# Gated attention of a four-layer network: rows weighted two steps ahead, routing one step sooner, DRAM rows for each group

## The chip, the cores and the metric

The kernel runs on one core of a Trainium2 chip. The metric is the device time of one execution in microseconds (us); the runs shown are three, and their median counts. TensorE does the matrix products, VectorE, ScalarE and GpSimd the elementwise work, and SP issues the DMAs.

## The reference, cut to what matters

Four layers of cross attention and feed-forward parts act on 128 sequences of 64 tokens with 128 features, so 8192 rows. The change touches the feed-forward part of the first layer alone, a causal attention whose projections are mixtures of 16 experts (64 features a head):

```python
rw = _gating(hidden_states, sim_matrix, gates)         # softmax over the experts that pass, 16 weights a token
q = einsum('bte,bted->btd', rw, einsum('btc,ecd->bted', hidden_states, q_proj))   # k and v alike
scores = where(causal, einsum('bqd,bkd->bqk', q, k) * scale, -inf)
attn = einsum('bqk,bkd->bqd', softmax(scores), v)
mixed = attn[:, :, None, :] * rw[..., None]
return einsum('bted,edc->btc', mixed, o_proj)
```

`_gating` normalises each token, takes logits against `sim_matrix`, keeps the positive ones, falls back to the two best experts where none is positive, and takes a softmax over what is kept.

## The kernel before

`gated_attention` works through n = 16 groups of 512 tokens (TG = 4 tiles of 128). Each engine has its own instruction list, in program order; they meet at semaphores. The loop body holds two groups (u = 0, 1), and each group has eight steps s, one for each pair of experts. While group g goes through attention, group g+1 is projected and group g+2 is normed and routed.

TensorE's list for one group g: `turn(g+2)` (L2146, transposes of the normed tokens); in step s `project(g+1, s)` (L2170 queries and keys, L2173 values, for the two experts of pair s); in step 0 `values(g)` (L2182); in steps 0 and 1 `back(g-1, 2)` and `back(g-1, 3)` (L2214, output projection); in step 1 `router(g+2)` (L2152, the logits) and `scores(g)` (L2190); in step 3 `turn_probs(g)` (L2196); in step 4 `attend(g)` (L2204); in step 5 `turn_gates(g+2)` (L2160); in steps 6 and 7 `back(g, 0)` and `back(g, 1)`.

VectorE multiplies the tokens of a group by the weights of an expert pair: `weight(g, p)` (L2391) writes one of four buffers `hw[p % 4]`, from which `project(g, p)` reads. It waits for its row DMA (`wide_in`) and for the project that used the buffer four pairs ago (`pair_done`). Its other work: `mask(g)` (L2401 and the reduction L2404) behind the scores, `normalise(g)` (L2408, L2410) behind ScalarE's exponentials, `mix(g, i)` (L2397) behind attend, `add(g-1)` (L2415), the eleven small parts of `routing(g+2)` (L2326 to L2384, a chain in which nearly each operation waits for the one before by the semaphore `link`), and the norm of group g+3 (`take_moments`, `scale`, L310). ScalarE evacuates PSUM and takes exponentials; in its list `gate_exp(g+2)` (L2268, behind part 8 of the routing) stands ahead of `take_probs(g)` (L2292), for which attend waits.

SP writes a group's 16 rows of weights to DRAM (`rows_out`, L2081, behind ScalarE's copy of the gates, L2272) and reads each row back, spread over all 128 partitions (`spread_wide`, L2088, 512 KB, one for each pair) or over 64 of them (`spread_split`, L2096, 256 KB, for the mix). Two DRAM buffers alternate between groups, and `rows_out` waits until the splits of the group two before have landed.

Of the kernel before, what the change touches and what calls it, by code (L numbers as in the profile page):

```python
# [5 lines left out]
FP = mybir.dt.float32  # L6
# [6 lines left out]
P = 128  # L13
# [4 lines left out]
GT = TG * P  # L18
HP = 8
DH = 64  # L20
NE0 = 16
# [8 lines left out]
def bc(ap, axis, n):  # L30

    shape = list(ap.shape)
    shape.insert(axis, n)
    return ap.unsqueeze(axis).broadcast_to(shape)


class Chip:
# [8 lines left out]
    def sem(self, name):  # L46
        s = self.nc.alloc_semaphore(name=name)
        self.own.append(s)
        return s
# [317 lines left out]
def need(eng, sem, v):  # L367

    if not isinstance(v, int) or v > 0:
        eng.wait_ge(sem, v)  # L370
# [1652 lines left out]
def by_twos_and_two(eng, n, body):  # L2023

    body(0)
    if n > 3:
        with eng.Fori(1, n - 2) as it:
            body(it)
    for it in range(max(n - 2, 1), n):
        body(it)  # L2030


def gated_attention(c, d):
# [4 lines left out]
    nc = c.nc  # L2038
    V, A, T, G = nc.vector, nc.scalar, nc.tensor, nc.gpsimd
    n = c.ngroup  # L2040
    NP, NW, NHW, NM = NE0 // 2, 4, 4, 4
# [3 lines left out]
    wide, split = [w([2, GT]) for _ in range(NW)], [w([2, GT]) for _ in range(NM)]  # L2045
# [3 lines left out]
    rwT, rw = [w([GT]) for _ in range(2)], [w([TG, NE0]) for _ in range(2)]  # L2049
# [4 lines left out]
    ps_q, ps_v = [c.ps[:, i, :] for i in range(2)], [c.ps[:, 2 + i, :] for i in range(2)]  # L2054
    ps_s, ps_m, ps_a, acc = (c.ps[:, 4 + i, :] for i in range(4))
    dup = c.w["dup"]
    rows = [nc.dram_tensor(f"gate_rows{i}", [NE0, GT], FP).ap() for i in range(2)]
    norm = Norm(c, "f0_ln", hn)
    sem = lambda s: c.sem("f0_" + s)
    ht_full, ht_out, r_ready, r_read, n2_ready, rn_ready, gexp, rw_ready, link, wt_full, wt_out, rows_in = (  # L2060
        sem(s) for s in ("ht_full", "ht_out", "r", "r_read", "n2", "rn", "gexp", "rw", "link", "wt_full", "wt_out", "rows"))
    wide_in, split_in = [sem(f"wide{i}") for i in range(NW)], sem("split")
# [6 lines left out]
    def left(g):  # L2069

        return not isinstance(g, int) or 0 <= g < n

    with nc.Block() as block:
        @block.sync
        def _(sp):
            def rows_out(g, u):

                sp.wait_ge(wt_out, g + 1)
                if not (isinstance(g, int) and g < 2):
                    sp.wait_ge(split_in, (g - 1) * NM * 32)  # L2080
                sp.dma_start(rows[u], rwT[u][0:NE0, :]).then_inc(rows_in, 16)  # L2081
                sp.wait_ge(rows_in, g * 16 + 16)

            def spread_wide(g, u, p):

                if not (isinstance(g, int) and g == 0 and p < NW):
                    sp.wait_ge(hw_ready, g * NP + (p - NW + 1) if p >= NW else g * NP - (NW - 1 - p))
                sp.dma_start(wide[p % NW], rows[u][2 * p:2 * p + 2, :].unsqueeze(0).broadcast_to((P, 2, GT))).then_inc(wide_in[p % NW], 16)  # L2088

            def spread_split(g, u, i):  # L2090

                if not (isinstance(g, int) and g == 0):
                    sp.wait_ge(mixed_ready, g * NM - (NM - 1 - i))
                for e in range(2):
                    src = rows[u].rearrange("(j e) k -> e j k", e=2)[e:e + 1, 2 * i:2 * i + 2, :]
                    sp.dma_start(split[i][e * DH:(e + 1) * DH, :, :], src.broadcast_to((DH, 2, GT))).then_inc(split_in, 16)  # L2096

            rows_out(0, 0)
            for p in range(NP):
                spread_wide(0, 0, p)  # L2100
            rows_out(1, 1)
            for p in range(NW):
                spread_wide(1, 1, p)

            def body(it):
                for u in range(2):
                    g = it * 2 + u
                    sp.wait_ge(qk_out, g + 1)
                    sp.dma_start(kT[0:DH, :], qk[DH:P, :]).then_inc(k_in, 16)
                    for p in range(NW, NP):  # L2110
                        if left(g + 1):
                            spread_wide(g + 1, 1 - u, p)
                        if p == NW + 1:
                            for i in range(NM):
                                spread_split(g, u, i)
                    if left(g + 2):
                        rows_out(g + 2, u)
                        for p in range(NW):
                            spread_wide(g + 2, u, p)

            by_twos_and_two(sp, n // 2, body)
# [19 lines left out]
        def _(te):  # L2141
# [7 lines left out]
            def router(g, u):  # L2149
                te.wait_ge(ht_out, g + 1)  # L2150
                for t in range(TG):
                    last = T.matmul(ps_m[:, t * NE0:(t + 1) * NE0], hT[u][:, t * P:(t + 1) * P], c.w["l0f_sim"][:, :],  # L2152
                                    start=True, stop=True)
                last.then_inc(r_ready, 1)
# [22 lines left out]
            def values(g):  # L2177

                te.wait_ge(v2_out, g + 1)
                need(te, pt_out, g)  # L2180
                for t in range(TG):
                    last = T.matmul(ps_s[:, t * P:(t + 1) * P], v2[:, t * P:(t + 1) * P], dup[:, :], start=True, stop=True)  # L2182
                last.then_inc(vd_full, 1)
# [41 lines left out]
            def body(it):  # L2225
                for u in range(2):
                    g = it * 2 + u
                    for s in range(NP):
                        if s == 0 and left(g + 2):
                            turn(g + 2)  # L2230
                        if left(g + 1):
                            project(g + 1, 1 - u, s)
                        if s == 0:
                            values(g)
                        if s < 2 and left(g - 1):
                            back(g - 1, 2 + s)
                        if s == 1:
                            if left(g + 2):
                                router(g + 2, u)
                            scores(g)  # L2240
                        if s == 3:
                            turn_probs(g)
                        if s == 4:
                            attend(g)
                        if s == 5 and left(g + 2):
                            turn_gates(g + 2, u)
                        if s >= 6:
                            back(g, s - 6)
# [66 lines left out]
        def _(ve):  # L2315
# [70 lines left out]
            def weight(g, u, p):  # L2386

                ve.wait_ge(wide_in[p % NW], (g * (NP // NW) + (p // NW + 1)) * 16)
                if not (isinstance(g, int) and g == 0 and p < NHW):
                    ve.wait_ge(pair_done, g * NP + p - NHW + 1 if p >= NHW else g * NP - (NHW - 1 - p))  # L2390
                V.tensor_tensor(hw[p % NHW], bc(hT[u], 1, 2), wide[p % NW], ALU.mult).then_inc(hw_ready, 1)  # L2391

            def mix(g, i):
                if i == 0:
                    ve.wait_ge(at_ready, g + 1)
                    ve.wait_ge(split_in, (g + 1) * NM * 32)
                V.tensor_tensor(mixed[i], bc(ps_a, 1, 2), split[i], ALU.mult).then_inc(mixed_ready, 1)  # L2397
# [29 lines left out]
            norm.vector(ve, 2)  # L2427
            for p in range(2, NP):
                weight(0, 0, p)
            weight(1, 1, 0)  # L2430

            def body(it):
                for u in range(2):
                    g = it * 2 + u
                    for s in range(NP):
                        if s >= 5:
                            mix(g, s - 5)
                        if s == 0 and left(g - 1):
                            mix(g - 1, 3)
                        if s == 2:  # L2440
                            mask(g)
                        if s == 3:
                            normalise(g)
                        if s < NP - 1 and left(g + 1):
                            weight(g + 1, 1 - u, s + 1)
                        if s == NP - 1 and left(g + 2):
                            weight(g + 2, u, 0)
                        if s == 2 and left(g - 1):
                            add(g - 1)
                        if 2 <= s <= 4 and left(g + 2):  # L2450
                            for part in ((0, 1, 2, 3), (4, 5, 6, 7, 8), (9, 10))[s - 2]:
                                routing(g + 2, u, part)
                        if s == 5 and left(g + 3):
                            ve.wait_ge(n2_ready, g * TG + 3 * TG)
                            norm.take_moments(ve, g + 3)
                        if s == 6 and left(g + 3):
                            norm.scale(ve, g + 3)
# [129 lines left out]
```

## Time and profile before

| what | value |
|---|---|
| median of 3 runs (lowest to highest) | 3279.08 us (3277.92 to 3280.07) |
| profiled execution, its span | 3276.91 us, 3275.1 us |
| TensorE matmul busy in the span | 3015.4 us (92%) |
| TensorE weight loads | 2295.4 us (70%) |
| VectorE, ScalarE, GpSimd busy | 2212.9 (68%), 1564.1 (48%), 1206.4 us (37%) |

The gated attention runs from about 410 to 1045 us of the span. Busy shares are taken over all layers; what a change in this part does is read from this part's own stretch. In rows of instructions in order of time the columns are start, length, engine, line, operation, output and input, shapes and count; in brackets stands the engine's idle time before it and what ended it.

### The profile page before, as it was taken

The numbers are of one execution on the slowest core, as the hardware profiler recorded it, in microseconds if no ns is written. First come the engines' busy times: TensorE is split into PE (matmuls) and PEld (weight loads), VectorE is DVE, ScalarE is ACT, GpSimd is POOL, SyncE is SP. The second block draws the span as 40 slices with busy tenths as digits, with TensorE's granted clock in tenths as the row PEclk, the third lists the DMA queues.
The fourth block names the chain that finished last, engine by engine and source line by source line (L and its number), as shares of the span: only waits on it lengthen the run. The fifth ranks groups of instructions, "written<-read, shape, count | busy, mean of one in ns | idle before, by whom it ended". The sixth has DMA issues, their size and how long they took to land. (4 is left out here: it accounts for less than half of the span.)

```text
span 3275.1 us, 90989 instructions
## 1 busy us (share of the span) xinstructions
PE 3015.4 (92%) x35250; PEld 2295.4 (70%) x35250; DVE 2212.9 (68%) x6060; ACT 1564.1 (48%) x2876; POOL 1206.4 (37%) x1408
## 2 busy tenths in 40 slices
PE   3999879999997999969997999999988999999978
PEld 2888735555555788846766888888876888888864
DVE  3677656566664555568776777777767777777755
ACT  1777611111112677636664333333335666666646
POOL 3666410000001766565441000000005766766643
PEclk8999989999998999979998999999999999999989
DMA  5000046665562000011111333333320000000001
GB/s 156 12 10 10 4 132 191 184 176 159 168 193 64 12 10 10 3 47 24 26 24 51 103 102 103 102 102 101 104 81 9 9 9 10 10 7 10 10 1 52
DMA packets 109623, 212.02 MB, mean 65 GB/s; under 512 B 18736, under 2 KB 28912, under 8 KB 108944
## 3 DMA queue, kind: packets, MB, share of 16 engines
q1 hardware_dynamic: 105232, 200.32, 21.0%
q10 hardware_dynamic: 4224, 9.59, 1.0%
q8 instruction: 91, 1.49, 0.2%
q14 instruction: 76, 0.62, 0.1%
HBM read 198.31 MB, written 5.77 MB: 62 GB/s over the span
## 5 line engine op out<-in xcount | busy, mean ns | idle before, releaser
L348 PE MATMUL ps<-parts 128*128 128x512 f32 (+2 forms) x1568 | 640.7, 409 | 46.4 <-DVE parts L953 27.6
L349 PE MATMUL ps<-parts 128*128 128x512 f32 (+2 forms) x1568 | 565.8, 361 | 0.0
L350 PE MATMUL ps<-parts 128*128 128x512 f32 (+2 forms) x1568 | 563.0, 359 | 0.0
L318 POOL TENSOR_TENSOR rstd<-mv,eps 128x4 f32<-128x4 f32 x112 | 23.8, 213 | 1223.4 <-DVE mv L301 1223.4
L348 PEld LDWEIGHTS ps<-parts 128*128 128x128 f32 (+1 forms) x1568 | 299.1, 191 | 184.9 <-ACT work L804 99.8
L1852 ACT ACTIVATE work<-ps 128x512 f32<-128x512 f32 x272 | 162.5, 597 | 453.5 <-PE ps L350 453.4
L549 POOL TENSOR_TENSOR work<-work 128x512 f32<-128x512 f32 x256 | 267.0, 1043 | 194.5 <-DVE work L923 192.6
L350 PEld LDWEIGHTS ps<-parts 128*128 128x128 f32 (+1 forms) x1568 | 298.9, 191 | 46.1
L349 PEld LDWEIGHTS ps<-parts 128*128 128x128 f32 (+1 forms) x1568 | 300.9, 192 | 13.5
L1818 PEld LDWEIGHTS ps<-early,work 128*128 128x128 f32 x2176 | 281.7, 191 | 29.8 <-DVE work L1909 11.4
L1818 PE MATMUL ps<-early,work 128*128 128x128 f32 x2176 | 289.4, 276 | 8.2 <-DVE x L2016 8.1
L1899 DVE TENSOR_TENSOR work<-work,ps 128x512 f32<-128x512 f32 x272 | 185.8, 683 | 134.2 <-PE ps L1818 120.9
L921 DVE TENSOR_REDUCE work<-work 128x8 f32<-128x512 f32 (+1 forms) x256 | 174.9, 683 | 143.5 <-ACT work L821 143.5
L2170 PE MATMUL ps<-work,early 128*128 128x512 f32 x512 | 249.4, 610 | 12.1 <-DVE work L2391 12.1
L903 DVE SCALAR_TENSOR_TENSOR ps<-ps,work 128x512 f32<-128x512 f32 x192 | 133.9, 697 | 164.6 <-PE ps L660 155.4
L804 ACT ACTIVATE work<-ps 128x512 f32<-128x512 f32 x256 | 152.8, 597 | 173.7 <-PE ps L350 170.7
L863 ACT ACTIVATE work<-ps 128x512 f32<-128x512 f32 x256 | 152.9, 597 | 133.7 <-PE ps L672 132.6
L907 DVE TENSOR_REDUCE work<-ps 128x8 f32<-128x512 f32 x256 | 176.5, 689 | 51.6 <-PE ps L660 45.0
L672 PE MATMUL ps<-work 64*64 64x64 f32 x8192 | 179.1, 225 | 20.1 <-ACT work L854 19.8
L821 ACT ACTIVATE work<-work 128x512 f32<-128x512 f32 (+1 forms) x256 | 161.9, 632 | 54.1 <-DVE work L915 52.1
L1909 DVE TENSOR_TENSOR work<-work 128x512 f32<-128x512 f32 x256 | 177.2, 692 | 15.2 <-DMA work<-expert_rows 2.6
L672 PEld LDWEIGHTS ps<-work 64*64 64x64 f32 x8192 | 145.5, 135 | 55.8 <-issue 33.6
(311 smaller groups left out, 6205.4 us busy)
## 6 DMA issues: line engine op xcount, KB each, us to landing
work<-gate_rows SPq DMA_DIRECT2D x128, 512.0 KB, 5.5
work<-expert_rows SPq DMA_DIRECT2D x512, 128.0 KB, 2.9
work<-gate_rows SPq DMA_DIRECT2D x128, 256.0 KB, 7.7
work<-in_ctxT SPq DMA_DIRECT2D x72, 192.0 KB, 2.4
out<-x SPq DMA_DIRECT2D x16, 256.0 KB, 2.3
work<-work SPq DMA_DIRECT2D x224, 16.0 KB
work<-work SPq DMA_DIRECT2D x16, 128.0 KB, 2.7
early<-in_l0f_w ACTq DMA_DIRECT2D x1, 1536.0 KB, 11.9
```

What stands on the lines that cost most here:

```text
L348: T.matmul(out, lh, rh, start=True, stop=False)
L349: T.matmul(out, lh, rl, start=False, stop=False)
L350: return T.matmul(out, ll, rh, start=False, stop=True)
L549: G.tensor_tensor(pn[t % 2], pr[t % 2][:, :, 0:S], bc(rec[t % 2], 2, S), ALU.mult).then_inc(p_ready, 1)
L672: last = T.matmul(ps_o[e * DH:e * DH + DH, b, j, :], vp[t % 2][rows, e, j, :], ptT[rows, j, b * S:b * S + S], start=True, stop=True)
L907: V.tensor_reduce(mx[t % 2], ps_s, AX.X, ALU.max).then_inc(max_ready, 1)
L921: V.tensor_reduce(den[t % 2], pr[t % 2], AX.X, ALU.add).then_inc(sum_ready, 1)
L1818: last = T.matmul(acc[:, t * D:(t + 1) * D], aT[b][:, t * P:(t + 1) * P], c.w["l2f_d"][:, j, :], start=(j == 0 and t == 0), stop=(j == NB ...
L1852: A.activation(sg[b], ps_g[b], ACT.Silu).then_inc(silu_ready, 1)
L1899: out = V.tensor_tensor(aT[b], sg[b], ps_u[b], ALU.mult)
L1909: V.tensor_tensor(aT[b], aT[b], wb[j % WR], ALU.mult).then_inc(a_ready, 1)
L2170: T.matmul(ps_q[u], c.w["l0f_w"][:, at:at + P], hw[p % NHW][:, e, :], start=(p == 0 and e == 0), stop=(p == NP - 1 and e == 1))
```

## The change

Rows are weighted two pairs ahead and not one; `weight` moves ahead of `mask` and `normalise` in a step. `router(g+2)` moves from step 1 to step 0, the routing on VectorE from steps 2 to 4 to steps 1 to 3, `turn_gates(g+2)` from step 5 to step 4. The two DRAM buffers become one tensor with 16 rows for each group, addressed by the group's number, and the wait for the splits of an earlier group goes. ScalarE's and GpSimd's lists are unchanged.

```diff
-    rows = [nc.dram_tensor(f"gate_rows{i}", [NE0, GT], FP).ap() for i in range(2)]
+    rows = nc.dram_tensor("gate_rows", [n * NE0, GT], FP).ap()
...
                 sp.wait_ge(wt_out, g + 1)
-                if not (isinstance(g, int) and g < 2):
-                    sp.wait_ge(split_in, (g - 1) * NM * 32)
-                sp.dma_start(rows[u], rwT[u][0:NE0, :]).then_inc(rows_in, 16)
+                sp.dma_start(rows[bass.ds(g * NE0, NE0), :], rwT[u][0:NE0, :]).then_inc(rows_in, 16)
...
-                sp.dma_start(wide[p % NW], rows[u][2 * p:2 * p + 2, :].unsqueeze(0).broadcast_to((P, 2, GT))).then_inc(wide_in[p % NW], 16)
+                sp.dma_start(wide[p % NW], rows[bass.ds(g * NE0 + 2 * p, 2), :].unsqueeze(0).broadcast_to((P, 2, GT))).then_inc(wide_in[p % NW], 16)
...
-                    src = rows[u].rearrange("(j e) k -> e j k", e=2)[e:e + 1, 2 * i:2 * i + 2, :]
+                    src = rows[bass.ds(g * NE0 + 4 * i, 4), :].rearrange("(j e) k -> e j k", e=2)[e:e + 1, :, :]
...
                         if s == 0:
                             values(g)
+                            if left(g + 2):
+                                router(g + 2, u)
                         if s < 2 and left(g - 1):
                             back(g - 1, 2 + s)
                         if s == 1:
-                            if left(g + 2):
-                                router(g + 2, u)
                             scores(g)
...
-                        if s == 5 and left(g + 2):
+                        if s == 4 and left(g + 2):
                             turn_gates(g + 2, u)
...
-            weight(1, 1, 0)
+            weight(1, 1, 0), weight(1, 1, 1)
...
                             mix(g - 1, 3)
+                        if s < NP - 2 and left(g + 1):
+                            weight(g + 1, 1 - u, s + 2)
+                        if s >= NP - 2 and left(g + 2):
+                            weight(g + 2, u, s - NP + 2)
                         if s == 2:
                             mask(g)
                         if s == 3:
                             normalise(g)
-                        if s < NP - 1 and left(g + 1):
-                            weight(g + 1, 1 - u, s + 1)
-                        if s == NP - 1 and left(g + 2):
-                            weight(g + 2, u, 0)
                         if s == 2 and left(g - 1):
                             add(g - 1)
-                        if 2 <= s <= 4 and left(g + 2):
-                            for part in ((0, 1, 2, 3), (4, 5, 6, 7, 8), (9, 10))[s - 2]:
+                        if 1 <= s <= 3 and left(g + 2):
+                            for part in ((0, 1, 2, 3), (4, 5, 6, 7, 8), (9, 10))[s - 1]:
                                 routing(g + 2, u, part)
```

## Rows read from the trace of the kernel before

**Rows 1.** A stretch of 20 us: busy of PE, PEld, DVE, ACT, POOL; clock, DMA.

```profile
660.00:680.00 20.00, 19.05 (x77) 7.81 (x73) 17.17 (x51) 2.18 (x8) 1.21 (x2) 1.00 0.29 85
```

**Rows 2.** Waits, 430 to 1010 us: total us, times, longest us.

```profile
DVE work L2401 <- PE ps L2190: 162.8, 15, 11.3
...
PE ps L2196 <- DVE work L2410: 3.6, 13, 0.3
```

**Rows 3.** TensorE in order of time, one group.

```profile
644.92 0.60 PE L2146 MATMUL ps<-ident,work 128*128 128x128 f32 x4
...
656.57 1.16 PE L2190 MATMUL ps<-work 64*128 64x128 f32 x8
...
662.49 1.08 PE L2173 MATMUL ps<-work,early 128*64 128x512 f32 x4
663.85 0.66 PE L2196 MATMUL ps<-ident,work 128*128 128x128 f32 x4 [0.28 <-DVE work L2410]
664.98 1.98 PE L2170 MATMUL ps<-work,early 128*128 128x512 f32 x4 [0.48 <-DVE work L2391]
666.90 1.08 PE L2173 MATMUL ps<-work,early 128*64 128x512 f32 x4
668.17 1.15 PE L2204 MATMUL ps<-work 128*128 128x128 f32 x8 [0.20 <-ACT work L2292]
669.16 1.88 PE L2170 MATMUL ps<-work,early 128*128 128x512 f32 x4
...
671.99 0.60 PE L2160 MATMUL ps<-ident,work 128*16 128x128 f32 x4
...
681.85 0.60 PE L2146 MATMUL ps<-ident,work 128*128 128x128 f32 x4
```

**Rows 4.** TensorE in order of time, group 14, which has no routing.

```profile
993.35 1.08 PE L2173 MATMUL ps<-work,early 128*64 128x512 f32 x4
994.36 0.66 PE L2196 MATMUL ps<-ident,work 128*128 128x128 f32 x4
994.85 1.88 PE L2170 MATMUL ps<-work,early 128*128 128x512 f32 x4
...
1001.49 1.98 PE L2170 MATMUL ps<-work,early 128*128 128x512 f32 x4
```

**Rows 5.** VectorE in order of time, the same group as rows 3.

```profile
657.76 0.69 DVE L2401 SCALAR_TENSOR_TENSOR work<-ps,causal 128x512 f32<-128x512 f32 x1 [11.10 <-PE ps L2190]
...
659.09 1.22 DVE L2391 TENSOR_TENSOR work<-work 128x1024 f32<-128x1024 f32 x1
...
660.22 0.74 DVE L2415 SCALAR_TENSOR_TENSOR x<-ps,tg,x 128x512 f32 x1
...
660.88 0.21 DVE L2326 TENSOR_TENSOR work<-ps,work 128x64 f32<-128x64 f32 x1
...
662.89 0.17 DVE L2408 RECIPROCAL work<-work 128x4 f32<-128x4 f32 x1
...
664.84 0.22 DVE L2350 SCALAR_TENSOR_TENSOR work<-work 128x64 f32<-128x64 f32 x1
...
667.18 1.22 DVE L2391 TENSOR_TENSOR work<-work 128x1024 f32<-128x1024 f32 x1
...
668.32 0.22 DVE L2377 TENSOR_TENSOR work<-work 128x64 f32<-128x64 f32 x1
```

**Rows 6.** SP and VectorE in order of time; last, wide reads' landing times.

```profile
673.33 0.32 SPq L2081 DMA_DIRECT2D gate_rows<-work  x1
674.99 1.75 SPq L2088 DMA_DIRECT2D work<-gate_rows  x4
675.17 1.11 DVE L310 TENSOR_SCALAR work<-x,mv,rstd 128x128 f32 x4
679.46 1.23 DVE L2391 TENSOR_TENSOR work<-work 128x1024 f32<-128x1024 f32 x1 [2.04 <-DMA work<-gate_rows]
DMA to landing us min/median/max: 3.2/5.5/13.0
```

## The prediction

> **What bounds the kernel now.** I read first the table of 20 us stretches of the stage that the change touches: in 660 to 680 us TensorE is busy 19.05 of 20.00 us at a granted clock of 1.00, VectorE 17.17, and no DMA share over 0.29 [rows 1]. So a group costs what TensorE's list costs, plus its stalls. One group of 512 tokens runs from one turn (L2146) to the next: 681.85 - 644.92 = 36.93 us [rows 3]. Second, the waits by line: VectorE stands 162.8 us in 15 groups in front of the mask (L2401), up to 11.3 us a time, waiting for the scores; and TensorE waits for the normalised probabilities (L2410) in 13 groups [rows 2]. Third, the instructions in order of time. The reader is to compare start-to-start times of TensorE in a stalled group [rows 3] with group 14, which has no routing and does not stall [rows 4]:
> - project's second half to the transposes of the probabilities: 663.85 - 662.49 = 1.36, in group 14 994.36 - 993.35 = 1.01: stall 0.35, ended by L2410.
> - those transposes to the next project: 664.98 - 663.85 = 1.13, in group 14 994.85 - 994.36 = 0.49: stall 0.64, ended by a weighting (L2391).
> - that project runs 1.98 instead of 1.88 [rows 3, 4]: 0.10, its weights being late.
> - to attend: 668.17 - 666.90 = 1.27 for 1.01: stall 0.26, ended by ScalarE's copy L2292.
> In all 1.35 us a group; without them 35.58. Fourth, VectorE between scores and normalise [rows 5], and the path from the gates to the first weighting of the later group [rows 6].
>
> **What the change does, part by part.**
>
> *The weightings two steps ahead.* VectorE's work is the same; the order differs. Today there stand behind the mask, in the order of the rows: weighting 3 (659.09 to 660.22, 1.13), the residual add (0.66), routing parts 0 to 3 (660.88 to 662.89, 2.01), normalise, weighting 4, routing parts 4 to 8 (664.84 to 667.18, 2.34), weighting 5 (667.18 to 668.32, 1.14) [rows 5]. In the new list weighting 3 and 4 and parts 0 to 3 come ahead of the mask, into the 11.10 us in which VectorE idles there [rows 5]; they need 2 x 1.14 + 2.01 = 4.3 us, and the routing matmuls, one step sooner on TensorE, come early enough for parts 0 to 3. If that cover were gone, the mask and with it the scores' whole chain would be late by what exceeds it. With weighting 4 done before the mask, the 0.64 and the 0.10 go.
>
> *What is late next.* Behind the mask there now stand the add (0.66), parts 4 to 8 (2.34) and weighting 5 (1.14): 4.14 us, where 1.13 + 0.66 + 2.01 = 3.80 us stood. Normalise therefore comes not sooner but 0.34 us later, and the stall ahead of the transposes grows from 0.35 to 0.69. This is the step that keeps the gain small: the list ahead of the mask lost two weightings and four parts, but the one behind it took as much from later steps. An adjacency no row shows is the mask's reduction followed directly by the add; each operation there costs its slot (0.66 for the add), so I take 4.14; it could be lower by 0.13, the short step by which L2350's chain ends without a dependent, or higher by one more dependent step of 0.25 for each of two places (2.34 us over 10 operations is 0.23 each).
>
> *Attend.* L2292 waits on ScalarE behind the routing's exponential, which waits for part 8. Part 8 now ends ahead of normalise, so the copy follows the transposes at once and has project 4 (2.8 us) as cover. The 0.26 go; if the cover were gone they would stay.
>
> *Routing one step sooner on TensorE.* The router's small matmuls move between values and back, the gates' transposes (L2160) from behind project 5 to behind attend. Nothing is added, but neighbours change. Project 6 now follows project 5 directly, as in group 14, where that project runs 1.98 instead of 1.88 (1001.49 against 994.85) [rows 4]: 0.10. The scores, with 64 rows of the array, now follow back and not the 16-column router; for this no row stands, its bounds are 0 and the same 0.10, and I take 0.10, since it is again a load for another shape of the array that can't be hidden. Together 0.20.
> The Trainium skill, "TensorE: Matmul & The Clock Gate", section "Step-by-step: what each phase is for", says that the engine pulls a weight load ahead of running matmuls whenever it goes to the background buffer. By that rule both neighbours would cost nothing; the row of 1.98 at 1001.49, with no late operand, speaks against it [rows 4].
>
> *DRAM rows for each group.* The two row buffers become one tensor with a register in the address. One wait goes from SP, for splits of an earlier group; SP was not held there, it was held by the gates' copy, so nothing is won. Every DMA of the loop keeps its size and count: per group one write of the rows, eight wide and eight split reads. Address arithmetic per DMA is not seen before for these; its bounds are 0 and one more issue time (four wide ones take 1.75 us together [rows 6], 0.44 each). I take 0 in the sum, because of the cover in the next paragraph.
>
> *The gates, the DMAs and the norm of a later group.* The gates' transposes today start 27.07 us into the group, the row write follows 1.34 us behind, the wide reads 1.66 us behind that, and the first weighting of the later group 4.47 us behind these, having waited 2.04 us for its DMA [rows 3, 6]. In the new order they start at about 27.07 - 1.35 + 0.69 + 0.10 - 2.83 (project 5, from 669.16 to 671.99 [rows 3], now behind them) = 23.7 us. So the first weighting starts at 23.7 + 1.34 + 1.66 + 4.47 = 31.2 us, and ends at 32.3. It now stands on VectorE ahead of the scaling of group g+3 (L310, 1.11 us [rows 6]), which so ends at 33.4 us; behind it wait the next turn, at 36.5, and two mixes that are needed later still. Cover 3.1 us; past it, every us is one us of every group. The wide and split reads of the loop ask for the same bytes and start sooner, so they are not pressed.
>
> **Sum.** Per group -1.35 + 0.69 + 0.20 = -0.46 us; 36.93 becomes 36.47. Groups 1 to 13 stall (13 times in rows 2); group 0 has no add and less stall, yet normalise isn't late in it either, and I count it as one more: 14 x 0.46 = 6.4 us. Groups 14 and 15 have no routing ahead and change nothing, nor does the start: the one weighting that moves ahead of the loop follows the same neighbour as before. The profiled execution took 3276.91 us (span 3275.1 and 1.8 around it); 3276.91 - 6.4 = 3270.5. The median of the runs stands 2.17 above the profiled one, so 3272.7.
> By the skill's rule above, without the 0.20, the sum would be 14 x 0.66 = 9.2 us.
>
> **Rivals.**
> 1. *The change of neighbours is free.* Gain 14 x 0.66 = 9.2 us: 3269.9 us. For it: the scores' switch has no row; against it: 1.98 at 1001.49 [rows 4]. This is the rule named above. Chance 0.15.
> 2. *All stalls go.* If normalise came 0.69 us sooner than I say, the transposes would never wait: 14 x 1.15 = 16 us, 3263. For it: VectorE idles 11 us in front of the mask and could do more there. Against: nothing that stands behind the mask in the new list is moved ahead of it. Chance 0.07.
> 3. *Gain and loss cancel.* If VectorE needs 0.46 us more between mask and normalise than 4.14 (two dependent steps of 0.25 more), the stall before the transposes is 1.15 and nothing is left: 3279. It is also what is seen if the change does not take effect as ordered. For it: no row shows the new neighbours there. Against: every single slot has a row [rows 5]. Chance 0.16.
> 4. *Slower: the norm behind a weighting that waits for DRAM.* Place: VectorE, the first weighting of g+2 ahead of the scaling of g+3. Its cover of 3.1 us decides: a first wide read that lands 4.47 + 3.1 = 7.6 us behind its issue, or later, holds TensorE's turn. Reads took 3.2 to 13.0 us to land, median 5.5 [rows 6]; at 13.0 it costs 5.4 us in 13 groups, 70 us less the 6.4: 3343; at 8.6 us, 13 less 6.4: 3286. For it: the longest landing. Against: it is the first of its burst, the DMA engines are idle for most of the stretch before it (share 0.29 over 20 us [rows 1]), and the 4.47 of the row already holds whatever was queued. Chance 0.07.
> The forecast keeps 0.55.
>
> **How the numbers follow.** A measurement of this kernel can tell a difference of about 0.2%, 6.56 us, from none: the line is at 3272.5, right beside the forecast. The forecast's own range is 3270 to 3276 (4.14 lower by 0.13 or higher by 0.25 in each of 14 groups: -1.8 and +3.5). It gives 0.25 to faster and 0.30 to within; rival 1 gives 0.14 to faster and 0.01 to within, rival 2 0.07 to faster, rival 3 0.16 to within, rival 4 0.07 to slower. Faster 0.46, within 0.47, slower 0.07. The range of 8 in 10 leaves out rival 2 and 4 and takes in 1 and 3: 3266 to 3279.5.
>
> **What would show it.** In the changed profile a steady group's period is 36.4 to 36.6; the transposes L2196 start 0.6 to 0.8 us behind the project before them, ended by normalise; the project and attend behind them start without idle; the idle in front of the mask is about 4 us with weightings and routing ahead of it; the first weighting of the later group starts some 31 us into the group, having waited for its DMA, and no turn waits for the scaling. A turn with idle ended by L310, a mask later than 1.2 us behind the scores, or a period at 36.9 or over proves me wrong; a period under 36.2 too.

## The result, and the profile after

| | before | changed |
|---|---|---|
| median of 12 runs (lowest to highest) | 3279.95 us (3277.92 to 3282.61) | 3274.08 us (3271.14 to 3280.68) |
| profiled execution, its span | 3276.91, 3275.1 us | 3274.11, 3271.5 us |
| period of a steady group | 36.92 us | 36.42 us |

The ratio is 0.9984, 95% interval 0.9976 to 0.9991: 5.9 us less by the medians, where 6.4 was forecast. Line numbers behind the row buffers are two lower in the changed kernel (turn is L2144, project L2168 and L2171, the transposes of the probabilities L2194, normalise L2406 and L2408, weighting L2389).

TensorE of the changed kernel in order of time, one steady group, to be read beside [rows 3]:

```profile
684.30 0.60 PE L2144 MATMUL ps<-ident,work 128*128 128x128 f32 x4
...
688.56 0.96 PE L2150 MATMUL ps<-l0f_sim,work 128*128 128x16 f32 x8
689.37 2.03 PE L2212 MATMUL ps<-early,work 128*128 128x128 f32 x16
691.24 1.88 PE L2168 MATMUL ps<-work,early 128*128 128x512 f32 x4
...
701.96 1.08 PE L2171 MATMUL ps<-work,early 128*64 128x512 f32 x4
703.64 0.66 PE L2194 MATMUL ps<-ident,work 128*128 128x128 f32 x4 [0.60 <-DVE work L2408]
704.13 1.88 PE L2168 MATMUL ps<-work,early 128*128 128x512 f32 x4
705.95 1.08 PE L2171 MATMUL ps<-work,early 128*64 128x512 f32 x4
706.96 1.16 PE L2202 MATMUL ps<-work 128*128 128x128 f32 x8
707.95 0.60 PE L2158 MATMUL ps<-ident,work 128*16 128x128 f32 x4
...
711.21 1.98 PE L2168 MATMUL ps<-work,early 128*128 128x512 f32 x4
...
720.73 0.60 PE L2144 MATMUL ps<-ident,work 128*128 128x128 f32 x4
```

Three of the four stalls are gone: the project behind the transposes starts 0.49 us after them (1.13 before) and runs 1.88, attend follows after 1.01 (1.27 before). The one ahead of the transposes has grown: 703.64 - 701.96 = 1.68 us where an unstalled group takes 1.01 [rows 4], so 0.67 against 0.35. Project 6, at 711.21, runs 1.98 behind project 5. The router (688.56) now stands ahead of a block of back, which takes 691.24 - 689.37 = 1.87 us to the next start. In the kernel before that block stood behind values and took 1.79, and the router stood ahead of the scores (at 656.57 [rows 3]):

```profile
649.18 1.95 PE L2214 MATMUL ps<-early,work 128*128 128x128 f32 x16
650.97 1.88 PE L2170 MATMUL ps<-work,early 128*128 128x512 f32 x4
...
655.67 0.96 PE L2152 MATMUL ps<-l0f_sim,work 128*128 128x16 f32 x8
```

(In these rows 128\*128 is the part of the array that the loaded weights fill, 128x16 the operand that streams past.) VectorE of the changed kernel in the same group, beside [rows 5]:

```profile
689.68 0.23 DVE L2324 TENSOR_TENSOR work<-ps,work 128x64 f32<-128x64 f32 x1 [3.19 <-PE ps L2150]
691.75 1.23 DVE L2389 TENSOR_TENSOR work<-work 128x1024 f32<-128x1024 f32 x1
697.23 0.69 DVE L2399 SCALAR_TENSOR_TENSOR work<-ps,causal 128x512 f32<-128x512 f32 x1 [4.26 <-PE ps L2188]
...
698.56 0.74 DVE L2413 SCALAR_TENSOR_TENSOR x<-ps,tg,x 128x512 f32 x1
699.22 0.21 DVE L2348 SCALAR_TENSOR_TENSOR work<-work 128x64 f32<-128x64 f32 x1
701.55 1.22 DVE L2389 TENSOR_TENSOR work<-work 128x1024 f32<-128x1024 f32 x1
702.69 0.17 DVE L2406 RECIPROCAL work<-work 128x4 f32<-128x4 f32 x1
...
715.40 1.23 DVE L2389 TENSOR_TENSOR work<-work 128x1024 f32<-128x1024 f32 x1 [2.48 <-DMA work<-gate_rows]
716.54 1.11 DVE L310 TENSOR_SCALAR work<-x,mv,rstd 128x128 f32 x4
```

Parts 0 to 3 (689.68) and weighting 4 (691.75) now lie ahead of the mask, whose idle time fell from 11.10 to 4.26 us. From the add to normalise it is 702.69 - 698.56 = 4.13 us. The first weighting of the later group starts 31.1 us into the group, the scaling behind it ends at 717.65, and the next turn comes 3.08 us after that.

The stage, from its first turn to the next layer's first product, shows the gain by itself. First the kernel before, then the changed one:

```profile
1046.26 0.77 PE L348 MATMUL ps<-parts 96*128 96x512 f32 x1 [10.11 <-DVE parts L953]
```

```profile
417.05 1.12 PE L2144 MATMUL ps<-ident,work 128*128 128x128 f32 x4 [5.82 <-DVE work L310]
...
1043.86 0.76 PE L348 MATMUL ps<-parts 96*128 96x512 f32 x1 [10.11 <-DVE parts L953]
```

Before, the first turn stands at 412.52, so the stage takes 633.74 us; now it takes 626.81, 6.93 less. Yet the two spans differ by 3.6 us only: the changed kernel's profiled execution reached the stage 4.53 us later, and was 1.2 us shorter behind it. The last experiment looks at the late start.

### The profile page after: what moved, and what is told of

The parts are those of the page before. It is cut to its first block and busy times, and to the rows that moved or that the text cites. A ratio compares the mean times of both kernels' runs of the same rounds, so it can differ in the third digit from the quotient of the medians.

```text
span 3271.5 us, 91297 instructions
## 1 busy us (share of the span) xinstructions
PE 3015.5 (92%) x35250; PEld 2297.8 (70%) x35250; DVE 2213.1 (68%) x6060; ACT 1565.4 (48%) x2876; POOL 1207.5 (37%) x1408
## 5 line engine op out<-in xcount | busy, mean ns | idle before, releaser
L2168 PE MATMUL ps<-work,early 128*128 128x512 f32 x512 | 249.9, 611 | 6.4 <-DVE work L2389 6.4
L2389 DVE TENSOR_TENSOR work<-work 128x1024 f32<-128x1024 f32 x128 | 154.5, 1218 | 55.7 <-DMA work<-gate_rows 50.6
```

The costliest lines, as they stand in the source:

```text
L2168: T.matmul(ps_q[u], c.w["l0f_w"][:, at:at + P], hw[p % NHW][:, e, :], start=(p == 0 and e == 0), stop=(p == NP - 1 and e == 1))
```

## The experiments

The theory: the gain is VectorE's order alone, namely the weightings taken out of the way of normalise's successors; the routing's parts behind the mask cost 0.34 us, two new neighbours on TensorE 0.20. The main rival: the sooner routing, with the DMAs that follow it, is what gives the gain. All ratios are to runs of the kernel before taken beside them, and the period is the time from turn to turn in the profile.

| kernel | median us | ratio (95% interval) | period us |
|---|---|---|---|
| rows alone | 3281.65 | 1.0003 (0.9994 to 1.0012) | 36.91 |
| weightings alone | 3264.59 | 0.9956 (0.9943 to 0.9970) | 35.91 |
| routing alone | 3283.28 | 1.0010 (1.0001 to 1.0019) | 37.17 |
| changed, parts 0 to 8 in step 1 | 3266.42 | 0.9955 (0.9941 to 0.9968) | 35.76 |
| no stall, no new neighbour | 3262.73 | 0.9951 (0.9938 to 0.9964) | 35.57 |
| changed, gates in step 5 | 3275.42 | 0.9986 (0.9977 to 0.9995) | 36.33 |
| changed, gates in step 6 | 3326.40 | 1.0147 (1.0131 to 1.0164) | 40.4 to 41.5, one 39.3 |
| that, scaling first | 3295.99 | 1.0048 (1.0033 to 1.0062) | 37.2 to 38.1 |

**Rows alone.** The hunks of `rows`, `rows_out`, `spread_wide` and `spread_split`, nothing else.

> The kernel before with only the DRAM rows changed: one tensor with 16 rows for each group, addressed by the group's number, no wait for earlier splits. Theory (the gain lies in VectorE's order alone): a steady group keeps its period of 36.92 us, ratio to before 1.000. Rival (the removed wait or the fresh rows bring the DMAs sooner and that is the gain): the first wide read of a group is issued sooner than 29.6 us into the group and the period falls toward 36.42 us, ratio 0.998. If the address arithmetic costs, the four wide issues take more than 1.75 us together.

Neither the period nor the time moves, and the first wide reads go out 30.2 us into the group (615.50 to 645.73), not sooner than before (30.1). The address arithmetic is seen: SP's issues of four wide reads take 2.04 us in this kernel, where they took 1.75 [rows 6].

```profile
645.73 2.04 SPq L2086 DMA_DIRECT2D work<-gate_rows  x4
```

That is 0.07 us a wide read, and the eight split reads take 6.26 us for 5.18, 0.14 each; all of it is hidden. The rival that the rows themselves bring a gain falls.

**Weightings alone.**

```diff
-            weight(1, 1, 0)
+            weight(1, 1, 0), weight(1, 1, 1)
...
+                        if s < NP - 2 and left(g + 1):
+                            weight(g + 1, 1 - u, s + 2)
+                        if s >= NP - 2 and left(g + 2):
+                            weight(g + 2, u, s - NP + 2)
                         if s == 2:
                             mask(g)
```

(The two old calls of `weight` behind normalise go.)

> The kernel before with only the weightings two pairs ahead; routing, its matmuls and the DRAM rows as before. Theory: the stalls of 0.64 and 0.10 us at the project behind the transposes go, attend's 0.26 goes too since the routing's part 8 ends 1.1 us sooner, the stall of 0.35 ahead of the transposes stays, and no neighbours change on TensorE: period 36.92 - 1.00 = 35.92 us, 14 us in all, ratio 0.9957, more than the whole change. One thing can take some back: the scaling of group g+3 now stands behind a weighting whose rows come no sooner, and ends at about the time of the next turn, 0 to 0.3 us late. Rival (the sooner routing is what makes the weightings' lead possible): the turn waits for the scaling by 0.5 us or more and the period is 36.4 us or over.

The period is 35.91, 1.01 less than before: twice the gain of the whole change. TensorE, then VectorE in order of time:

```profile
643.67 0.60 PE L2146 MATMUL ps<-ident,work 128*128 128x128 f32 x4
...
661.24 1.08 PE L2173 MATMUL ps<-work,early 128*64 128x512 f32 x4
662.58 0.66 PE L2196 MATMUL ps<-ident,work 128*128 128x128 f32 x4 [0.27 <-DVE work L2410]
663.07 1.88 PE L2170 MATMUL ps<-work,early 128*128 128x512 f32 x4
...
679.57 0.60 PE L2146 MATMUL ps<-ident,work 128*128 128x128 f32 x4
```

```profile
676.99 1.23 DVE L2391 TENSOR_TENSOR work<-work 128x1024 f32<-128x1024 f32 x1 [5.14 <-DMA work<-gate_rows]
678.13 1.11 DVE L310 TENSOR_SCALAR work<-x,mv,rstd 128x128 f32 x4
```

The transposes still start 1.34 us behind the project where 1.01 is unstalled; the other stalls are gone. The weighting that waits for DRAM now waits 5.14 us and the scaling ends at 679.24, 0.33 us ahead of the turn: without the sooner routing the cover is nearly used up, but not exceeded. The rival falls: the lead of the weightings needs no sooner routing.

**Routing alone.** The hunks of `router`, `turn_gates` and the routing's parts, without the weightings and the rows.

> The kernel before with only the routing one step sooner (router in step 0, parts in steps 1 to 3, gates' transposes in step 4); weightings one ahead and DRAM rows as before. Theory: normalise comes 0.34 us later, its stall is 0.69 us; the stalls of 0.64 and 0.10 us stay, attend's 0.26 goes, the neighbours cost 0.10 to 0.20: period 36.92 + 0.34 - 0.26 + 0.1 to 0.2 = 37.1 to 37.2 us, ratio 1.001. Rival (the sooner routing brings the gain): period 36.4 to 36.6 us, ratio 0.998.

Slower: 37.17, with the stall ahead of the transposes at 0.67 and the next one as before:

```profile
668.58 1.08 PE L2173 MATMUL ps<-work,early 128*64 128x512 f32 x4
670.26 0.66 PE L2196 MATMUL ps<-ident,work 128*128 128x128 f32 x4 [0.60 <-DVE work L2410]
671.39 1.98 PE L2170 MATMUL ps<-work,early 128*128 128x512 f32 x4 [0.48 <-DVE work L2391]
```

So the change is one part that saves 1.01 us and one that by itself costs 0.25; together they save 0.50 and not 0.76, because attend's 0.26 goes with either (attend starts 1.01 us behind the project in both) and is counted once.

**Parts 0 to 8 ahead of the mask.**

```diff
-                            for part in ((0, 1, 2, 3), (4, 5, 6, 7, 8), (9, 10))[s - 1]:
+                            for part in ((0, 1, 2, 3, 4, 5, 6, 7, 8), (), (9, 10))[s - 1]:
```

> The changed kernel with routing parts 0 to 8 all in step 1, ahead of the mask, and only parts 9 and 10 behind normalise. Theory (parts 4 to 8, 2.34 us between mask and normalise, are what keeps the stall of 0.66 us ahead of the transposes): parts 0 to 8 fit into the idle time in front of the mask (4 us), the stall goes to 0 and the period from 36.42 to 35.76 us: 15 to 16 us below the kernel before, ratio 0.995. Rival (ScalarE's exponentials set normalise, or the mask gets late behind the longer list): the transposes keep 0.3 us or more of their stall, period 36.1 us or over.

The remaining stall goes: the transposes follow after 1.01. TensorE, then VectorE:

```profile
644.14 0.60 PE L2144 MATMUL ps<-ident,work 128*128 128x128 f32 x4
...
661.80 1.08 PE L2171 MATMUL ps<-work,early 128*64 128x512 f32 x4
662.81 0.66 PE L2194 MATMUL ps<-ident,work 128*128 128x128 f32 x4
...
679.90 0.60 PE L2144 MATMUL ps<-ident,work 128*128 128x128 f32 x4
```

```profile
657.07 0.69 DVE L2399 SCALAR_TENSOR_TENSOR work<-ps,causal 128x512 f32<-128x512 f32 x1 [1.88 <-PE ps L2188]
...
660.20 0.18 DVE L2406 RECIPROCAL work<-work 128x4 f32<-128x4 f32 x1
```

Normalise starts 3.13 us behind the mask where it took 5.46 in the changed kernel (697.23 to 702.69); the difference, 2.33, is the length of parts 4 to 8 [rows 5]. They were the rest of the stall. The idle time in front of the mask falls to 1.88 us and the mask is not late: it starts 1.19 us behind the start of the scores, as in the kernel before (656.57 [rows 3] to 657.76 [rows 5]).

**No stall, no new neighbour.** Weightings alone, and:

```diff
-                            for part in ((0, 1, 2, 3), (4, 5, 6, 7, 8), (9, 10))[s - 2]:
+                            for part in ((), (0, 1, 2, 3, 4, 5, 6, 7, 8), (9, 10))[s - 2]:
...
                     probs(g)
+                    take_probs(g)
                     if left(g + 2):
                         gate_exp(g + 2)
-                    take_probs(g)
-                    if left(g + 2):
                         take_gates(g + 2, u)
...
+                        if s == 6 and left(g + 3):
+                            norm.scale(ve, g + 3)
                         if s >= NP - 2 and left(g + 2):
```

(The old call of `norm.scale` goes.)

> The kernel before with weightings two pairs ahead, TensorE's list as before, and three moves: routing parts 0 to 8 all behind normalise, ScalarE's copy for attend ahead of the routing's exponential, the scaling of group g+3 ahead of the weighting that waits for DRAM rows. Theory (period = TensorE's list + stalls, and 0.20 us of the changed kernel's period are its new neighbours on TensorE): no stall is left and no neighbour changes, period 36.92 - 1.35 = 35.57 us, 18 to 19 us below before, ratio 0.9943, 0.19 us a group less than with parts 0 to 8 ahead of the mask. Rival (the neighbours are not what the 0.20 us is, or the later routing stalls the gates' transposes): period 35.76 us or more.

TensorE in order of time:

```profile
643.27 0.60 PE L2146 MATMUL ps<-ident,work 128*128 128x128 f32 x4
...
660.83 1.08 PE L2173 MATMUL ps<-work,early 128*64 128x512 f32 x4
661.84 0.65 PE L2196 MATMUL ps<-ident,work 128*128 128x128 f32 x4
...
678.84 0.60 PE L2146 MATMUL ps<-ident,work 128*128 128x128 f32 x4
```

The period is 35.57, what the prediction called the list without stalls (35.58), and 0.19 under the kernel with parts 0 to 8 ahead of the mask, which has no stall either but the new neighbours. Block by block TensorE's two lists differ in two places, 0.19 us together: from values to the project behind the scores 9.57 us with the new neighbours and 9.48 here, and project 6 1.92 against 1.82 to the next start. This is the fastest version of the study, though its total can't be told from the two others near it.
The Trainium skill, "TensorE: Matmul & The Clock Gate", section "Step-by-step: what each phase is for", has weight loads pulled ahead of running matmuls. Here the trace agrees in one place and not in another: in the changed kernel the first load of the project behind the gates' transposes starts 0.11 us ahead of its first product (708.28 and 708.39), while directly behind another project both start at 711.21 and the block runs 1.98 and not 1.88 us.

**Gates in step 5 and in step 6.** The changed kernel with one number altered, `if s == 5` or `if s == 6` ahead of `turn_gates(g + 2, u)`, and a third kernel that has step 6 and also calls `norm.scale` ahead of the weightings of step 6, as in the diff above.

> The changed kernel with the gates' transposes back in step 5, 2.8 us later. Theory of a cover (the scaling behind the waiting weighting has about 3 us to spare in the changed kernel): no turn waits, and project 6 no longer follows project 5 directly, so 0.10 us goes: period 36.32 us. Rival (the sooner gates are needed): the turn waits, period 36.6 us or over.

> The changed kernel with the gates' transposes in step 6, ahead of back: 5.7 us later than in the changed kernel. Theory: past the cover of about 3 us every us is paid: the first weighting starts 7.1 to 7.5 us behind the gates, at 36.4 to 36.9, the scaling ends 2.3 us later, and the next turn follows it: period 38.5 to 39.0 us, 2 us slower a group than before, ratio to before 1.008 to 1.010. Rival (wide reads land sooner when issued later, or the turn doesn't hang on this): period under 37.5 us.

> The kernel with the gates' transposes in step 6 and, besides, the scaling of group g+3 put ahead of the weighting that waits for its rows. Theory: the turn no longer waits for the scaling, but project 0 now waits for the weighting itself, which ends some 8.3 to 8.7 us behind the gates: period 37.3 to 37.7 us, so about 1.2 us of the price was the scaling's place in the list. Rival (the late rows themselves are the whole price): the same period as with the scaling behind, 38.5 us or over.

Step 5 costs nothing: the cover holds (the scaling ends at 680.82, 0.62 us ahead of the turn), and the 0.10 us of the neighbour comes back. Step 6 exceeds the cover. TensorE, VectorE and the granted clock there (the last fence: the 4.4 us behind the turn in two groups; the last three columns are clock, DMA share, GB/s):

```profile
658.00 0.60 PE L2158 MATMUL ps<-ident,work 128*16 128x128 f32 x4
...
667.67 0.66 PE L2144 MATMUL ps<-ident,work 128*128 128x128 f32 x4 [2.57 <-DVE work L310]
668.16 2.96 PE L2168 MATMUL ps<-work,early 128*128 128x512 f32 x4
...
708.33 0.65 PE L2144 MATMUL ps<-ident,work 128*128 128x128 f32 x4 [2.46 <-DVE work L310]
708.82 1.88 PE L2168 MATMUL ps<-work,early 128*128 128x512 f32 x4
```

```profile
665.37 1.23 DVE L2389 TENSOR_TENSOR work<-work 128x1024 f32<-128x1024 f32 x1 [8.14 <-DMA work<-gate_rows]
666.51 1.11 DVE L310 TENSOR_SCALAR work<-x,mv,rstd 128x128 f32 x4
```

```profile
667.60:672.00 4.40, 4.33 (x12) 1.51 (x12) 4.40 (x5) 2.09 (x9) 1.29 (x3) 0.64 0.89 305
708.30:712.70 4.40, 4.37 (x22) 2.33 (x22) 4.40 (x5) 2.09 (x9) 1.33 (x3) 1.00 0.92 320
```

The mechanism is as expected: the weighting starts 7.37 us behind the gates, the scaling ends 2.25 later, the turn follows at once, having idled 2.57 us. The size was missed. In the group from 708.33, whose clock stays at 1.00, the period is 39.27, 0.3 over the expected range; in the eleven others it is 40.4 to 41.5. There the granted clock fell behind the idle time: in the group from 667.67 it is 0.64 over 4.4 us and 0.50, the lower level of 1.2 GHz, from 669.60 to 671.60, and the first block of products took 2.96 for 1.88. The expectation had no term for that. Of 13 turns that came late, after 2.27 to 3.27 us of idle, eleven were followed by a clock of 0.66 to 0.69 over 5 us and two by 1.00 (after 2.46 and 2.27); as 2.33 us were followed by the fall too, the length of the idle time alone does not decide it. With the scaling put first, the period falls to 37.2 to 38.1 (37.65 on average): the turn is on time and the project waits for its weighting, as expected, and the clock stays at 1.00 behind the turn. So the scaling's place in the list cost 1.6 us a group where the clock held, more than the 1.2 expected, and about 3 with the lost clock.

**Both kernels once more.**

> The kernel before, once more. Theory: the 3 to 5 us by which the gated attention began later in the changed kernel's profile (first turn at 417.05 against 412.52 us) lie in the loads at the start and come and go with the execution; this run's first turn falls anywhere from 412 to 419 us, and the stretch from there to the next layer's first product is again 633.7 us. Rival (the changed program delays its own start): the first turn stays within 0.5 us of 412.5.

> The changed kernel, once more. Theory: period 36.42 us again, 626.8 us from the first turn to the next layer's first product, first turn anywhere from 412 to 419 us. Rival: the first turn stays within 0.5 us of 417.0.

The kernel before now starts its stage at 417.77 us and takes 633.59 from there; the changed one starts at 416.57 and takes 626.96, with a period of 36.42 again. The kernel before, first turn and next layer's first product:

```profile
417.77 1.12 PE L2146 MATMUL ps<-ident,work 128*128 128x128 f32 x4 [5.82 <-DVE work L310]
...
1051.36 0.77 PE L348 MATMUL ps<-parts 96*128 96x512 f32 x1 [10.11 <-DVE parts L953]
```

The kernel before started at 412.52 and now at 417.77, so its start varies by some 5 us between executions, and the 4.53 us need no cause in the change. The changed kernel's second start, 416.57, lies within the 0.5 us of 417.0 that its rival named, so that run by itself decides nothing. That the variation comes from the loads at the start is not shown.

## Why the prediction was right, and which terms were off

- **The stalls of 0.64, 0.10 and 0.26 go.** Held: 0.49, 1.88 and 1.01 us in their places. The weightings alone do this.
- **Normalise 0.34 us later.** Held: 4.13 us from the add to normalise, 4.14 forecast; stall 0.67, 0.69 forecast. The experiment with parts 0 to 8 ahead of the mask removes just this.
- **Neighbours 0.20.** The size held: the two kernels without stalls differ by 0.19, and rival 1 (free neighbours) falls. Of the two places named, only project 6 behind project 5 was right. For the other 0.10 the prediction named the scores' switch to 64 rows of the array, behind back and not behind a 16-column router. But the router's rows say 128\*128, and the switch was paid before the change too: the router takes 0.90 us ahead of the scores (655.67 to 656.57) and 0.81 behind values now (688.56 to 689.37). Back pays it now, 1.98 for 1.88 ahead of the scores. The new cost is back directly behind the router, 1.87 for 1.79, with 128\*128 in both. So this half of the term came out by luck, and why back costs more there stays open.
- **Period 36.47.** Measured 36.42. Group 0 gave 0.62 instead of 0.46 (32.67 to 32.05 us).
- **Address arithmetic at 0.** As a term it missed: issues take 0.07 to 0.14 us each more. It costs nothing, as the cover of 3.1 us holds (3.08 in the trace), and with the gates one step later it still holds.
- **Rival 4, slower.** It did not come in, but its mechanism is real: with the gates 5.7 us later the turn waits for the scaling. Its price in the prediction, one us for each us past the cover, was too low where the clock falls behind the idle time.
- **Rival 2, all stalls go,** was priced at 16 us and needed parts 4 to 8 out of the way; the kernel that does so is 14 us faster by the medians.
- **The total.** 3272.7 forecast, 3274.08 measured; 6.4 and 5.9 us of gain. The stage by itself gained 6.93 us, and 6.63 in the second pair of profiles. Whether the total gain is over 0.2% the runs leave open: the interval reaches from 0.9976 to 0.9991.

What the prediction did not see is that its own list held the better change. It priced the parts behind the mask, but it never asked what the weightings would bring without the routing's move, which is 1.01 us a group against 0.50.

## What to carry to other kernels

When an engine works through an ordered list, count the microseconds that stand between the operation that is released and the one that somebody waits for, in the old list and in the new: here that difference (3.80 to 4.14 us) and 0.20 us of new neighbours decided how much of a 1.35 us stall was won. Work belongs ahead of a wait that idles, not behind it, and two moves made together should be priced one by one. A waiting operation put ahead of an independent one needs a cover that is worked out, and idle time of TensorE can cost more than its length when the clock falls after it.

## What the runs showed of the hardware

- TensorE idle for 2.57 us ahead of the turn was followed in one group by a granted clock of 0.64 over 4.4 us, and idle for 2.46 us in the next by 1.00; the lower clock cost 1.4 us of period (40.66 against 39.27).
- DMAs whose DRAM address comes from a register took SP 0.07 us more each to issue (2.04 us for four against 1.75), of another shape 0.14 (6.26 for eight against 5.18). The loop's DMA from SBUF to SBUF, whose line did not change, took 0.54 for 0.51, so part of this may not be the address.
- A project's 128\*128 products ran 1.98 instead of 1.88 us directly behind another project's 128\*64 products or the 64\*128 scores, with the first weight load in the open, also where the operands were long there (project 6 at 711.21, weighted from 704.36 to 705.58). Behind the gates' transposes (128\*16) they ran 1.88, so not every other shape costs this; that the shape is the reason is argued, not shown.
